# Presetting the accumulators of a graph kernel's second pass on two engines, and making its first one-hots a turn early

### Which function is being tuned?

```python
def _L0_gnn_ref(X, edge_index, W_root, W_neigh, b):
    n = X.shape[0]                                   # 6250 nodes, D = 256
    row, col = (edge_index[0], edge_index[1])        # 106250 edges
    deg = jax.ops.segment_sum(ones, row, num_segments=n)
    denom = jnp.maximum(deg, 1.0)[:, None]
    neigh_sum = jax.ops.segment_sum(X[col], row, num_segments=n)
    neigh_mean = neigh_sum / denom
    H = jax.nn.relu(X @ W_root + neigh_mean @ W_neigh + b)
    diffs = jnp.abs(H[row] - H[col]) ** 2.0
    gg = jax.ops.segment_sum(diffs, row, num_segments=n) / denom
    return jnp.tanh(gg)

x = x + _L0_gnn_ref(_layernorm(x), edge_index, W_root, W_neigh, b)
x = x + moe(_layernorm(x))     # 8 experts, top 2, gelu between two 256 x 256 layers
```

### What was edited?

The first 24 of the 49 products with minus half the degree go to ScalarE, ahead of its first square of pass 2. The other 25 stay on VectorE and become a two-input operation that adds a row of zeros. The last turn of pass 1 makes the first 16 one-hots of pass 2 in place of 16 that nobody used, and the separate making of them between the passes goes.

```diff
--- before.py
+++ after.py
@@ -71,6 +71,7 @@
 CLEAR_GAP = 20
 COMBINE_FROM = (54, 61, 101, 109, 116)
 ACC_BUFS = 4
+ACT_HALVES = 24
 assert LIST_ENTRIES % TURN == 0 and LIST_CHUNKS // GROUP <= P and BLOCKS + 2 < 2 * ENTRY_TURNS
 assert TAB_LEN[1] <= TAB_Q * P and TAB_LEN[0] % TAB_Q == TAB_LEN[1] % TAB_Q == 0 and BLOCKS % 2 == 1
 assert BLOCKS % TBLK == 0
@@ -703,6 +704,9 @@
             half = stage_pass(CHUNKS, True)
             put(0, 0)
             put(0, 1)
+            for t in range(ACT_HALVES):
+                act.wait_ge(h_stored[t // TBLK], 16)
+                act.activation(rows[:, t, 0:D], rows[:, t, 0:D], ACT.Identity, scale=neg_half[:, t:t + 1]).then_inc(halves_set, 1)
             half(0, 0, None)
             half(0, 1, (0, 0))
             with act.Fori(1, last) as i:
@@ -940,10 +944,11 @@
                 v.tensor_scalar(onehot[:, slot // GROUP, slot % GROUP, :], iota_row[:, :], erow[:, ds(chunk, 1)],
                                 nblk[:, ds(k, 1)], ALU.subtract, ALU.is_equal).then_inc(oh_made, 1)
 
-            def add_half(i, h, base, lo, width, first, sort=None):
+            def add_half(i, h, base, lo, width, first, sort=None, next_pass=False):
                 k0 = TURN * i + GROUP * h
                 blocks = table_values(blk_row, k0, BLOCKS - 1)
-                chunks = table_values(chunk_row, k0 + TURN, CHUNKS)
+                ahead = GROUP * h if next_pass else k0 + TURN
+                chunks = table_values(chunk_row, ahead, CHUNKS)
                 for c in range(GROUP):
                     k = base + k0 + c
                     row = rows[:, ds(blocks[c], 1), lo:lo + width].rearrange("p a d -> p (a d)")
@@ -951,7 +956,7 @@
                         dve.wait_ge(added, k)
                     dve.wait_ge(mult_done, k + 1)
                     v.tensor_tensor(row, row, bank[(GROUP * h + c) % ACC_BUFS][:, 0:width], ALU.add).then_inc(added, 1)
-                    make_one_hot(k0 + c + TURN, chunks[c], GROUP * h + c)
+                    make_one_hot(ahead + c, chunks[c], GROUP * h + c)
                     if sort:
                         sort(k0 + c)
 
@@ -1004,6 +1009,7 @@
 
             dve.wait_ge(tab_loaded, 16 * 4)
             dve.wait_ge(rows_zero, TGRP)
+            dve.wait_ge(zeros_set, 1)
             first_one_hots()
 
             sort = sorted_list(1)
@@ -1039,9 +1045,11 @@
                 root_turn(i)
             root_turn(last_root)
             root_turn(last_root + 1)
-            with dve.Fori(last_root + 2, ENTRIES // TURN) as i:
+            with dve.Fori(last_root + 2, ENTRIES // TURN - 1) as i:
                 for h in range(2):
                     add_half(i, h, 0, D, D + 1, False)
+            for h in range(2):
+                add_half(ENTRIES // TURN - 1, h, 0, D, D + 1, False, next_pass=True)
 
             dve.wait_ge(added, ENTRIES)
             step(v.tensor_copy(deg[:, :], rows[:, :, 2 * D]))
@@ -1057,11 +1065,10 @@
                     own = rows[:, ds(t, 1), 0:D].rearrange("p a d -> p (a d)")
                     v.scalar_tensor_tensor(own, rows[:, ds(t, 1), D:2 * D].rearrange("p a d -> p (a d)"),
                                            rden[:, ds(t, 1)], own, ALU.mult, ALU.add).then_inc(h_sum, 1)
-            first_one_hots()
-            for g in range(TGRP):
-                dve.wait_ge(h_stored[g], 16)
-                for t in range(g * TBLK, (g + 1) * TBLK):
-                    v.tensor_scalar(rows[:, t, 0:D], rows[:, t, 0:D], neg_half[:, t:t + 1], None, ALU.mult).then_inc(halves_set, 1)
+            for t in range(ACT_HALVES, BLOCKS):
+                dve.wait_ge(h_stored[t // TBLK], 16)
+                v.scalar_tensor_tensor(rows[:, t, 0:D], rows[:, t, 0:D], neg_half[:, t:t + 1], zeros[:, :],
+                                       ALU.mult, ALU.add).then_inc(halves_set, 1)
             dve.wait_ge(rows_clear, TGRP)
             dve.wait_ge(halves_set, BLOCKS)
             with dve.Fori(0, ENTRIES // TURN) as i:
@@ -1430,7 +1437,7 @@
             with pe.Fori(last_root + 2, ENTRIES // TURN) as i:
                 multiply_turn(i, 0, D + 1, arrived)
 
-            made[0] = ENTRIES + TURN
+            made[0] = ENTRIES
             with pe.Fori(0, ENTRIES // TURN) as i:
                 multiply_turn(i, ENTRIES, 2 * D, squared)
 
```

### What did one profiled run look like?

How to read it: one execution, slowest core, us unless ns; L and a number is a source line. 1 busy time by engine, 2 the same in 40 slices (tenths; PEclk the granted TensorE clock), 3 DMA queues, 4 the chain that set the end, 5 groups by cost and what they waited for, 6 DMA issues and landing times.

```text
span 2750.7 us, 42198 instructions
## 1 busy us (share of the span) xinstructions
PE 2099.3 (76%) x6300; PEld 1054.3 (38%) x6301; DVE 2096.1 (76%) x5522; ACT 745.5 (27%) x2031; POOL 1826.0 (66%) x1889
## 2 busy tenths in 40 slices
PE   0767777777777777755999999999999995559992
PEld 0533333433444444421222222222222222559991
DVE  7688887776677777668888888888888888856774
ACT  9821111000000000012333333333333334634430
POOL 0057777777777777767777777777777773366254
PEclk9977877778889889877999999999999998569996
DMA  4133333354444444344333333333333335246674
GB/s 116 67 97 101 103 101 103 104 131 139 132 145 145 145 145 144 105 122 127 105 105 105 105 105 104 104 105 105 105 105 105 104 105 181 82 142 212 203 211 138
DMA packets 189290, 337.37 MB, mean 123 GB/s; under 512 B 40149, under 2 KB 129431, under 8 KB 189207
## 3 DMA queue, kind: packets, MB, share of 16 engines
q0 software_dynamic: 89280, 243.91, 30.7%
q1 hardware_dynamic: 99927, 92.55, 10.5%
HBM read 273.02 MB, written 63.30 MB: 122 GB/s over the span
## 4 chain that ended last, share of the span: by engine, by line
POOL 34%; DMA 19%; issue 18%; PE 15%; ACT 3%; ACTq 2%; DVE 2%; POOLq 1%; DVEq 0%
POOL ring L498 33%; DMA ring<-h_rows,stage 9%; DMA ring<-xw_rows,stage 9%; PE ps L1378 4%; PE ps L1489 4%; PE ps L1499 4%; ACTq L645 2%; PE ps L1455 1%; ACT stage L639 1%; PE ps L1477 1%; POOL rows L540 1%; ACT rows L727 1%; PE ps L1445 1%; ACT ring L658 1%; ACTq L639 0%
## 5 line engine op out<-in xcount | busy, mean ns | idle before, releaser
L1378 PE MATMUL ps<-ring,onehot 128*128 x3712 | 1666.8, 565 | 423.1 <-ACTq L660 233.4
L953 DVE TENSOR_TENSOR rows<-rows,ps 128x257 f32 (+1 forms) x1856 | 1029.7, 555 | 457.5 <-PE ps L1378 418.3
L1378 PEld LDWEIGHTS ps<-ring,onehot 128*128 128x128 f32 x3712 | 669.4, 211 | 1408.7 <-issue 1376.9
L498 POOL DMA_INDIRECT ring<-xw_rows,stage x832 | 799.9, 961 | 263.8 <-issue 227.6
L498 POOL DMA_INDIRECT ring<-h_rows,stage x832 | 800.6, 962 | 258.4 <-issue 227.9
L940 DVE TENSOR_SCALAR onehot<-iota_row,erow,nblk 128x128 f32<-128x128 f32 x1888 | 693.3, 370 | 2.4 <-issue 2.0
L658 ACT ACTIVATE ring<-ring 128x256 f32<-128x256 f32 x832 | 346.5, 416 | 672.2 <-DMA ring<-h_rows,stage 672.0
L639 ACT COPY stage<-idx_i 128x8 int32 (+1 forms) x208 | 40.8, 197 | 925.0 <-DMA ring<-xw_rows,stage 491.1
L529 POOL DMA_INDIRECT expert_rows<-rows,idx_i x98 | 105.0, 1071 | 113.4 <-DVEq L1200 84.2
L821 DVE TENSOR_TENSOR big<-big 128x256 f32<-128x256 f32 x448 | 170.1, 421 | 3.8
L540 POOL DMA_INDIRECT rows<-expert_results,idx_i x91 | 89.8, 987 | 115.7 <-DMA expert_results<-ring 75.1
(11 more groups left out here) (164 smaller groups left out, 1127.8 us busy)
## 6 DMA issues: line engine op xcount, KB each, us to landing
expert_rows<-zeros SPq DMA_DIRECT2D x17, 896.0 KB, 4.5
ring<-expert_rows SPq DMA_DIRECT2D x119, 128.0 KB, 2.7
expert_results<-ring SPq DMA_DIRECT2D x119, 128.0 KB, 2.6
ring<-xw_rows,stage POOLq DMA_INDIRECT x832, 2.8
ring<-h_rows,stage POOLq DMA_INDIRECT x832, 2.7
xw_rows<-rows SPq DMA_DIRECT2D x7, 896.0 KB, 4.1
h_rows<-rows SPq DMA_DIRECT2D x7, 896.0 KB, 4.2
rows<-in_x SPq DMA_DIRECT2D x6, 896.0 KB, 11.1
```

Source lines behind the costliest of these rows:

```text
L498: pool.indirect_dma_start(ring[:, (slot + 1) % TURN, 0:D], None, table, bass.IndirectOffsetOnAxis(ap=stage[:, h, c:c + 1], axis=0))\
L953: v.tensor_tensor(row, row, bank[(GROUP * h + c) % ACC_BUFS][:, 0:width], ALU.add).then_inc(added, 1)
L1378: mm(bank[s % ACC_BUFS][:, 0:width], onehot[:, h, c, :], ring[:, ds(chunks[c] % TURN, 1), 0:width].rearrange("p a d -> p (a d)"), start=Tr ...
```

### What were the times without the change?

| | |
|---|---|
| median of 3 runs | 2753.36 us (2752.91 to 2755.82) |
| the profiled execution | 2752.41 us, span 2750.7 us |
| TensorE matmul busy | 2099.3 us, 76% |
| VectorE busy | 2096.1 us, 76% |
| ScalarE busy | 745.5 us, 27% |
| GpSimd busy | 1826.0 us, 66% |
| chain that ended last | GpSimd 34%, DMA 19%, issue 18%, TensorE 15% |
| L498, gathers of h_rows | 832, mean 962 ns |
| L940, one-hots | 1888, mean 370 ns |
| L953, adds to `rows` in both passes (257 or 512 wide) | 1856, mean 555 ns |

### What did the forecast say?

The prediction took GpSimd's gathers to bound pass 2 and expected the second gather 11.3 us earlier, nearly all reaching the end: 2753.4 - 11.3 = 2742.1 us. It forecast 2742 us, 2739 to 2747 in 8 cases of 10.

### Did it help?

About level: a run takes 0.38% less time than it did.

The changed kernel took 2743.02 us (median of 6 runs, 2741.5 to 2746.08) against 2754.59 us for the kernel before beside it (6 runs, 2749.98 to 2756.6): a ratio of 0.9962, 95% interval 0.9949 to 0.9974. That is 7 to 14 us less, 10.5 us by the ratio.

What follows compares the result with a forecast made beforehand.

Steps and rivals of the forecast that it cites:

- the bound and the place: Pass 2: bound by GpSimd's gathers; between the passes the first gather's 12.22 us is a stall, nearly all 11.3 us gained reach the end.
- two-input operations leave GpSimd open: Between the passes: only the long row of one-input VectorE operations shuts GpSimd out; second gather at 1249.7, not 1260.99, 11.3 us gained.
- the removed one-hots were not the bound themselves: Between the passes: taking 16 one-hots, 0.37 us each, off VectorE was not itself what brings the gain.
- the end of VectorE's row: Between the passes: last store lands near 1247.5, so VectorE ends near 1247.5 + 7 x 0.40 = 1250.3 without a stall.
- The feared slower kernel: Start of pass 2: TensorE at the lower clock for some 50 more entries, 0.5 us each, about 2767 us; slower 0.02.
- the prediction's own sum: Whole kernel: time before less the gain at the second gather, 2753.4 - 11.3 = 2742.1 us.

### Why the time was forecast rightly and the reason for it was half wrong

**The main cause.** The gain comes from VectorE ending its work between the passes earlier, counted from the last store of h. A preset is one of the 49 products of a block of h with minus half the degree. GpSimd's first gather of pass 2 starts when that store has landed, but stays held until VectorE's unbroken row of presets ends, and then needs some 0.8 us more. It took 12.22 us before and 3.89 us after. In the five kernels that have presets on VectorE, in rows of different lengths and of both forms, it ended 0.81 to 0.83 us behind the row's end. With VectorE's presets left out it took 0.95 us. Pass 2 is bound by the 832 gathers, so the 8.34 us that the second gather gained were still 8.18 us at the last one, and the kernel's ratio of 0.9962 (7 to 14 us) fits.

**Where the 8.3 us come from.** Counted from the first gather's start, VectorE's row ended at 1259.87 - 1248.46 = 11.41 us before and at 1253.21 - 1250.15 = 3.06 us after. The 24 presets given to ScalarE take 24 x 0.40 = 9.6 us off the two-input row and the 16 one-hots 5.5 us, while the two-input form adds 49 x (0.398 - 0.264) = 6.6 us, with 19.48 / 49 and 12.95 / 49 for one: 9.6 + 5.5 - 6.6 = 8.5 us. Each part was undone alone. With the 16 separate one-hots put back alone, 5.38 of the 8.34 us were lost. With all 49 presets on VectorE the whole gain was lost (ratio to the kernel before 0.9999). With VectorE's presets back in the one-input form nothing was lost that can be measured (0.9969, interval 0.9957 to 0.9980), and the gather came 1.9 us earlier: the new form is, by the trace, a small cost.

**Right: the bound and the place.** The prediction read the first gather of 12.22 us beside a row of VectorE operations as a stall and not as the price of a first gather, took the gathers for the bound of pass 2, and forecast that what the second gather gained would arrive at the end. All of that held.

**Wrong: "two-input operations leave GpSimd open".** The prediction held that only the long row of one-input operations shut GpSimd out. This step forecast that the first gather would take 0.95 us and the second start 11.3 us earlier; it took 3.89 us and the gain was 8.34. With all 49 presets in the two-input form the gather took 13.38 us. The evidence for the step was a memset of GpSimd that took its usual 1.59 us beside two-input sums. That was true and told of memsets only: a memset reads nothing, and the gather takes its indices from `stage` in SBUF. The Trainium skill, SBUF — State Buffer, section "Who interferes with whom", says that a VectorE instruction with two SBUF inputs contends with a GpSimd instruction that reads SBUF and not with one that only writes it, and that one in a two-port perf mode, which `tensor_scalar` can enter, shuts GpSimd out altogether. The traces agree with both halves: 1.59 us for the memset beside two-input presets, 4.36 us beside one-input ones, and a held gather beside either. The same section infers that a `tensor_tensor` with both inputs in SBUF doesn't hold up descriptor generation, since that needs the write side. A gather as a whole is held by two-input presets all the same, as its 13.38 us show. Which part of it is held, the read of its indices or the writing of its descriptors, no run here tells.

**Wrong: "the removed one-hots were not the bound themselves".** They lay ahead of the row that held the gather. Put back alone, they made the gather take 9.27 us and cost 5.38 us of the start, more than half of the gain.

**Missized: the end of VectorE's row.** The prediction let VectorE wait for the last store and end 7 operations behind it, 8.65 us behind the start of the last relu. But 25 presets at 0.40 us take 10 us; when VectorE came to the last seven, the store had landed, so there was no wait, and the row ended 1.2 us later than predicted, at 9.87. This mattered only since the row did hold the gather.

**The feared slower kernel.** The prediction saw its strongest danger in some 50 more entries with TensorE at its lower clock. TensorE had been idle for 43.3 us in the kernel before and for 35.0 us in the changed one. Read in slices of 1 us, its granted clock was then 0.50 of full speed (1.2 GHz) for the first 3.5 us of pass 2's matmuls in the kernel before and for 5.7 us in the changed one, and then 1.00 (2.4 GHz). The first 10 us hold 16 matmuls, eight entries, in either kernel, so the lower clock lasted for a few entries and cost nothing that can be seen.

**Why 2742 us was so near.** In part by luck. The predicted gain was 11.3 us and the difference of the medians 2754.59 - 2743.02 = 11.6, but the traces give 8.3 us for the stretch. With 8.3 the prediction's own sum would have given 2753.4 - 8.3 = 2745.1 us, which also lies in its range of 2739 to 2747. The 3 us between are within what a few runs of this kernel scatter (2749.98 to 2756.6 us for the kernel before alone), and an interval of 7 to 14 us holds either figure. The traces of the changed kernel and of its four variants, not the time, show which one is right.

### What carries over to other kernels?

When a gather or another DMA issued by GpSimd takes ten times its usual time, look for a row of back-to-back VectorE operations that ends just before it does, and ask what moves the end of that row: fewer operations on VectorE, an earlier start, or a shorter form. Not every row holds a gather, so compare its time beside each kind of operation. Going from one input to two did not free a gather that reads its indices; it freed a memset, which only writes, so a memset that runs freely is no witness for a gather. Work that looks off the path, as the one-hots here, is on it when it stands ahead of such a row.

### What did the runs show of the hardware?

- A row of presets holds the gather as one: with 49 two-input operations at 0.40 us each the gather did not get through between two of them in 12.56 us (1250.06 to 1262.62).
- Not every row of VectorE operations holds it. Within pass 2 of the kernel before, VectorE's adds from PSUM and its one-hots run back to back here, and the gather beside them took 0.95 us:

```profile
1268.44 0.34 DVE L940 TENSOR_SCALAR onehot<-iota_row,erow,nblk 128x128 f32<-128x128 f32 x1
1268.49 0.95 POOL L498 DMA_INDIRECT ring<-h_rows,stage  x1 [0.30 <-issue]
1268.75 0.69 DVE L953 TENSOR_TENSOR rows<-rows,ps 128x512 f32 x1
```

- A pause was enough, and the holding is mutual. In the changed kernel with VectorE's presets in the one-input form, VectorE paused for 0.30 us at 1246.09, and the memset, held since 1243.26, then ran until 1247.62. The next VectorE operation started at 1246.40 and was held in its turn. The view of VectorE's operations on `rows` in that kernel, from 1246 us on (count, shortest, median and longest ns):

```profile
L1070 DVE TENSOR_SCALAR rows<-rows,neg_half x15: 333/344/1373, 1245.7 to 1250.8; 128x256 f32<-128x256 f32 x15
```

The longest, 1373 ns against a median of 344, is the one at 1246.40.
